# Eight DRAM-to-DRAM weight conversions moved from the convolution stage to the up stage

**Profiler page.** One profiled execution on the slowest core, in us unless ns is written; L12 is line 12 of the kernel. 1 busy time (PEld: TensorE's weight loads), 2 busy tenths in 40 slices (PEclk: granted clock), 3 DMA queues, 4 the chain that ended last, 5 costly groups with the idle time before them and its releaser, 6 DMA issues.

```text
span 3141.8 us, 56000 instructions; the slowest of 8 cores (3108.9 to 3141.8 us)
## 1 busy us (share of the span) xinstructions
PE 2954.2 (94%) x21030; PEld 2003.6 (64%) x21030; DVE 2039.8 (65%) x3202; ACT 1087.9 (35%) x1763; POOL 411.1 (13%) x780
## 2 busy tenths in 40 slices
PE   3899999998899999999999999999999999999992
PEld 2788888744344444444444444478888877888881
DVE  6888888734466431454444444477777797788977
ACT  4777777654461000123222322301212212222313
POOL 0111111200001111111111111111111111111110
PEclk8899999999998999999999999999999999999995
DMA  7899999999886899788898999889999978888984
GB/s 239 129 159 158 159 155 157 149 128 153 225 245 121 126 133 149 133 142 147 136 143 140 154 151 154 144 269 204 226 234 199 247 247 195 224 224 245 242 279 188
DMA packets 160789, 569.80 MB, mean 181 GB/s; under 512 B 19169, under 2 KB 45569, under 8 KB 152834
## 3 DMA queue, kind: packets, MB, share of 16 engines
q0 software_dynamic: 101760, 414.34, 73.2%
q1 hardware_dynamic: 50698, 139.60, 13.9%
q10 hardware_dynamic: 8064, 12.28, 2.1%
HBM read 773.84 MB, written 132.14 MB: 288 GB/s over the span
## 4 chain that ended last, share of the span: by engine, by line
PE 78%; DMA 11%; DVE 6%; issue 3%; ACT 1%; ACTq 0%; SPq 0%; DVEq 0%; POOL 0%; POOLq 0%
PE ps L818 29%; PE ps L1056 24%; PE ps L919 12%; PE ps L983 3%; DMA pool<-downbf 3%; PE ps L1027 2%; PE ps L750 2%; DMA pool<-wconv 2%; DMA pool<-projw 1%; DMA moesp<-pool 1%; DMA pool<-bk 1%; DMA pool<-moesp 1%; PE ps L807 1%; PE ps L738 1%; DMA pool<-usp 1%
## 5 line engine op out<-in xcount | busy, mean ns | idle before, releaser
L1056 PE MATMUL ps<-pool 128*128 128x256 bf16 x8960 | 985.7, 273 | 27.5 <-DVE pool L1755 27.5
L1056 PEld LDWEIGHTS ps<-pool 128*128 128x128 bf16 x8960 | 876.5, 98 | 136.7 <-issue 32.9
L818 PE MATMUL ps<-pool 128*128 128x512 bf16 x4368 | 944.0, 379 | 1.2 <-DVE pool L1626 0.8
L818 PEld LDWEIGHTS ps<-pool 128*128 128x128 bf16 x4368 | 427.0, 98 | 517.1 <-issue 4.0
L919 PE MATMUL ps<-pool 128*128 128x256 bf16 x4608 | 506.7, 273 | 4.6 <-DVE pool L1450 3.5
L919 PEld LDWEIGHTS ps<-pool 128*128 128x128 bf16 x4608 | 451.8, 98 | 59.3 <-issue 6.0
L1749 DVE TENSOR_TENSOR pool<-pool 128x1024 bf16<-128x1024 bf16 x320 | 220.8, 690 | 170.8 <-PE ps L1056 117.7
L1260 ACT ACTIVATE pool<-ps 128x512 f32<-128x512 f32 x156 | 92.9, 597 | 536.9 <-PE ps L818 336.3
L700 POOL DMA_DIRECT2D pool<-downbf x260 | 137.3, 528 | 701.4 <-PE ps L1056 644.5
L1755 DVE TENSOR_TENSOR pool<-pool 128x1024 bf16<-128x1024 bf16 x320 | 219.2, 685 | 8.6 <-DMA downbf<-pool 8.2
L1265 ACT ACTIVATE ps<-ps 128x512 f32<-128x512 f32 x128 | 74.5, 582 | 296.0 <-DVE ps L1671 122.5
(11 more groups left out here) (234 smaller groups left out, 2937.0 us busy)
## 6 DMA issues: line engine op xcount, KB each, us to landing
pool<-downbf POOLq DMA_DIRECT2D x260, 512.0 KB, 9.5
pool<-wconv POOLq DMA_DIRECT2D x144, 512.0 KB, 11.9
pool<-upw POOLq DMA_DIRECT2D x128, 512.0 KB, 12.3
downbf<-downw POOLq DMA_DIRECT2D x118, 512.0 KB, 13.0
pool<-xpad SPq DMA_DIRECT2D x16, 2048.0 KB, 11.3
pool<-downw POOLq DMA_DIRECT2D x60, 512.0 KB, 11.1
pool<-fc1w POOLq DMA_DIRECT2D x32, 512.0 KB, 11.0
x2sp<-pool SPq DMA_DIRECT2D x8, 2048.0 KB, 9.1
```

The source lines that it names most:

```text
L818: it = te.matmul(pbf[pair_bank(j, i)], w[:, k * 128 : (k + 1) * 128], x[:, k * 512 : (k + 1) * 512], start=(k == 0), stop=(k == 15))
L1056: it = te.matmul(pbf[down_bank(f, i)][:, p * 256 : (p + 1) * 256], dfm7[:, 2 * gr + a, fi, p * 128 : (p + 1) * 128], b[:, a, bi], start=(g ...
```

**Starting point.**

- median of 3 runs: 3123.54 us (3121.06 to 3124.5)
- profiled execution, its own time: 3142.88 us
- its span (core 1, the slowest of 8): 3141.8 us (cores 3108.9 to 3141.8)
- granted TensorE clock, mean of the span: 0.973
- PE busy: 2954.2 us (94%)
- DVE busy: 2039.8 us (65%)
- ACT busy: 1087.9 us (35%)
- POOL busy: 411.1 us (13%)
- conversions, downbf<-downw: x118, 512.0 KB, 13.0 us from issue to landing
- convolution loads, pool<-wconv: x144, 512.0 KB, 11.9 us
- up loads, pool<-upw: x128, 512.0 KB, 12.3 us
- GpSimd's DMA queue (software_dynamic): 414.34 MB, 73.2% of 16 engines' span

**Task.**

```python
def attn(x):
    x = conv1d(x, conv_w, window=3, 'SAME') + conv_b        # 4096 -> 3 * 1024
    q, k, v = split(x)                                      # blocks of 128 rows
    o = softmax(mask(scale * q_heads @ k_heads.T)) @ v_heads
    return (o @ wo + bo) @ proj_w + proj_b                  # 1024 -> 4096

def ffn(x):
    rw, _ = top_k(x @ gate_w, 2)
    h = relu(x @ up_w) ** 2                                 # 4096 -> 8192
    shared = h @ down_w                                     # 8192 -> 4096
    moe = ((x @ fc1_w) @ expert_w) * rw.sum(-1)             # 4096 -> 2048 -> 2048
    return layernorm(shared + moe @ fc2_w, gamma, beta)

x = x + layernorm(attn(layernorm(x)))
x = x + ffn(layernorm(x))
```

**Change tried.** The GpSimd program issued one conversion after every 18th convolution load (8 in 144). It no longer does. Instead it issues one in every fourth step of the up stage, behind the load of the third granule of the step (8 in 32 steps), beside those already there (one behind every fourth granule, and one behind every second granule of a step in the first 30 steps). The list of granules and their order are the same, 118 in all, and all still stand ahead of the down stage's loads.

```diff
             po.dma_start(conv_sl[n % N_CONVSL].rearrange("p (a b) -> p a b", a=16),
                          dwconv[p // 2, i][:, (p % 2) * 16 : (p % 2) * 16 + 16, :]).then_inc(cw[n % N_CONVSL], 16)
-            if n % 18 == 17:
-                convert(1)
         wk3 = wk_sb.rearrange("p (k c) -> p k c", k=WDC)
...
             if E_PAIR <= g < E_EXP and g % 2 == 1:
                 convert(1)
             if g >= E_UP and (g % 4 == 3 or (g % 4 == 1 and g < E_UP + 120)):
+                convert(1)
+            if g >= E_UP and (g - E_UP) % 16 == 6:
                 convert(1)
         po.wait_ge(sem["cvt"], 16 * len(CVT_PRE))
```

**Forecast.** The prediction took TensorE as the convolution's limit, with the DMA queue full beside it (share 1.00). It summed -5 us there and +2.5 us in the up stage to -2.5 us, forecasting 3121 us, range 3111 to 3132.

**Effect.** About level: a run takes 0.43% more time than it did.

| | kernel before | changed kernel |
|---|---|---|
| median | 3124.02 us (6 runs) | 3139.55 us (6 runs) |
| undisturbed runs | 3121.1 to 3127.3 us | 3134.3 to 3140.0 us |
| ratio, 95% interval | | 1.0043 (1.0025 to 1.0062) |
| profiled execution, span of its slowest core | 3141.8 us | 3133.3 us |

The change makes the kernel slower by 0.43%, 13 to 14 us. (Both medians include runs in which one die ran at a lower clock; the ratio leaves them out.) The profiled execution of the kernel before was a long one of its kind (3142.9 us against a median of 3124.0), so the two profiles are compared stage by stage and not by their spans. The stages of these two executions do not add up to the 13 to 14 us either: in the mean of the cores the up stage is 14.5 us longer, but it starts 8.4 us earlier and what follows it is 7 us shorter (1073.5 and 1066.5 us).

The account below looks back on a forecast made before the run.

Parts of the forecast that it names:

- Where the change costs: Up stage: the fourth granule's load lands just in time, so late conversions may delay the sum needing it, 2 to 3 us.
- The price of a late conversion: Up stage, 1800 to 2000 us: last two or three conversions cost about 1 us each, 2 to 3 us in all.
- The first five or six fit into gaps: Up stage, first 520 us: at DMA share 0.87, the first five or six added conversions fit into gaps.
- A step was taken as 22.5 us: Up stage: one conversion goes in every fourth step, each step lasting about 22.5 us.
- What the convolution gives back: Convolution: TensorE regains at most about 5 us, 3.5 us for sums and perhaps 1.5 us of the wk wait.
- The way to the other side: Up stage: no slack behind any conversion, all 8 cost 2 to 3.3 us each, about 3138 us; slower had chance 0.23.

**Why the prediction was wrong.**

It said 3121 us, no change, with 5 us back in the convolution and 2.5 us lost in the up stage. Measured were 3139.6 us, 0.43% more. The main cause: the up stage's DMA queue has no room for the eight conversions, so each one that cannot be absorbed delays the load of the step's fourth granule, and TensorE waits for the weight sum that needs it. On core 1 these waits went from 0.3 to 15.0 us and the up stage from 774.2 to 792.6 us, 18.4 us more where 2.5 were forecast (788.9 instead of 774.4 us in the mean of the cores, 795 on the worst). With the eight conversions added there and none taken out of the convolution the up stage grew to 797.6 us on another chip, with a ratio of 1.0056.

- **Where the change costs: right.** The prediction named the load of the fourth granule, which lands just in time, and the sum behind it as the place. Of the 18.4 us that core 1 lost in the up stage, 14.7 are waits for that sum.
- **The price of a late conversion: this step failed, and it is the largest part.** The prediction gave the last two or three 1 us each, 2 to 3 us in all, on the ground that a step without one makes up for it. They cost 2.84, 4.20 and 4.20 us, 11.2 us. The load behind the conversion landed 3.9 us later (35.6 instead of 31.7 us of the step), and that delay is a wait in full, since the load had been 0.29 us late already. The next steps make up the queue's backlog, but TensorE does not get a wait back.
- **"The first five or six fit into gaps": this step failed too, and cost less.** It was read from a DMA share of 0.87 over 520 us. That mean covers two kinds of steps. Up to 1765 us the share of four steps is 0.77 to 0.91, and the free time is one gap in each step of 24.2 us, around the issue of the fourth granule's load, of 2.4 to 4.1 us in the steps that were to carry a conversion; a conversion holds the queue for 3.3 to 3.8 us. It made that load 2.3 us later where it had 1.4 us to spare, and four early ones cost 0.5 to 0.9 us each, 3.2 us on core 1. From 1765 us on the share is 1.00, so the sixth conversion, counted among those that fit, had no gap at all: it is the one of 2.84 us. The room of the early steps is also used up when the conversions stand closer: with all eight in the first 16 steps each cost 2.2 us in the mean of the cores, against 1.3 us for the early ones on the same chip when one step in four had one.
- **Not in the sum: the clock.** Behind the two waits of 4.20 us TensorE ran at its lower level for a moment (granted clock 0.99 in that stretch), and the matmuls took 1.4 us longer each time. Of core 1's 18.4 us, 3.7 are not waits, and these two times 1.4 us are among them. Where the eight were added alone, longer matmuls made up 9.8 of the 30 us that core 1 lost.
- **Not in the sum: slower transfers.** GpSimd's queue needed 633 us of packet time in the up stage before and 684 us after, in the mean of the cores, 51 us more, where eight conversions of 3.7 us are 30. The 60 conversions that were there already make up the rest: a conversion's packet took 3.3 us before and 3.7 after, a load's 428 and 426 ns.
- **A step was taken as 22.5 us; it is 24.2.** This made no difference to the outcome.
- **What the convolution gives back: about right on this core, not seen in the time.** The wait for weight sums went from 3.5 us to nothing. The wait for wk stayed (2.9 us), although no conversion stood before it any more. On core 1 the convolution ended at 612.3 us before (not at 604, as given with the profile before) and at 607.3 after, and took 4.5 us less; in the mean of the cores it went from 507.4 to 505.3 us. With the conversions taken out alone the ratio was 0.9998 (0.9981 to 1.0015), an interval in which a gain of 2 to 5 us cannot be seen. Where these us went is open: on that chip the up stage started no earlier, in the changed kernel's own profile it started 8.4 us earlier than before, and neither of these was isolated.
- **The way to the other side came out in the number, in part by luck.** The prediction had described it: no slack behind any conversion, all eight cost 2 to 3.3 us each, about 3138 us. It got a chance of 0.23. Not all eight cost that much: on core 1 the first cost nothing, four cost 0.5 to 0.9 us and three 2.8 to 4.2, and the clock added the rest. The row that spoke for it was its own: a load 0.29 us late means no slack for anything ahead of it, and that holds for the late steps.

That the place within the step is not the cause was shown by issuing the conversions behind the fourth granule's load: the up stage took 798.7 us, against 797.6 with them added behind the third. That the number of transfers is not the cause was shown with eight added ones of 64 of the 2048 columns each: 775.1 us, ratio 0.9998. What is not shown is whether a conversion costs by the time that it holds the queue or by the memory traffic that it adds.

The Trainium skill, page "DMA: Bandwidth & Descriptors", section "Two DMAs through the same engine are not ordered", says that descriptors in one queue of one DMA engine start in order. The trace is in line with it, as far as landings tell of starts: third granule, conversion and fourth granule landed at 27.7, 31.5 and 35.6 us of the step, in the order of issue. The Trainium skill, same page, section "Issuing engines are not separate DMA queues", says that all issuers' transfers run on the same 16 engines and that issuing from several engines saves only sequencer time. No run here moved a transfer to another issuer.

**What to carry to other kernels.**

Before a transfer is put into a stage, take the load of that stage that lands last before its use and ask how late it may be. If TensorE already waits a little for it, nothing ahead of it in the queue is free: here a conversion made the load 3.9 us later, all of it was a wait, and moving the conversion elsewhere in the step did not help. A mean DMA share of 0.87 says little: look at each part of the stage by itself, and compare the length of the gap in one step, and what the load has to spare, with the time that one transfer holds the queue. And moving work out of a full stage is worth only what the busiest engine waited there, here at most 5 us out of 26 us of queue time.

**What was not expected of the hardware.**

- A conversion of half as many columns held the DMA engines for 65% and 79% of the time of a whole one in the same trace (cores 1 and 0), not for a half: eight packets of 0.30 and 0.37 us on each DMA engine instead of one of 3.7 us.
- Filling the queue slows what is in it. With eight conversions added alone, and against the kernel with the conversions only taken out on the same chip, a load's packets of 4096 bytes took 444 ns in the mean of the cores instead of 427, a conversion's 3.8 us instead of 3.4, and the packet time of GpSimd's queue in the up stage rose by 68 us for 30 us of added packets.
- The same eight conversions cost the up stage 14.5 us on the first chip and 22 to 24 us on the second, wherever they stood in it. One difference is in the traces: on the second chip the loads' packets grew slower with the conversions (427 to 444 ns), on the first they did not (428 to 426 ns). In the changed kernel the cores differ too, 782 to 795 us. Why is open in both cases.
